# A table read four numbers at a time, the gate product first in a pass, and the expert stages of layer 2 one block apart

**Profile.** The page is one execution under the profiler, slowest core; times in us unless marked ns, Lnnn a source line. Parts: engine busy times, 40 slices in busy tenths (PEclk is TensorE's granted clock), DMA queues, the critical chain, the costliest instruction groups (busy, mean ns, idle before and its releaser), DMA issues.

```text
span 999.1 us, 17482 instructions
## 1 busy us (share of the span) xinstructions
PE 848.2 (85%) x5237; PEld 672.9 (67%) x5237; DVE 575.8 (58%) x1679; ACT 363.3 (36%) x1007; POOL 390.7 (39%) x411
## 2 busy tenths in 40 slices
PE   2999998931999999467468988979988989999997
PEld 1787776720788888467357777859545667777786
DVE  5647888470567767287458877852354443444243
ACT  3434352520334444022247767812154232222221
POOL 7300628275556666575444553000047102334000
PEclk9999999975989999788779999996999998999998
DMA  9244203788545553482367775400243202332222
GB/s 354 48 158 95 75 18 107 285 242 248 177 138 154 157 158 92 169 303 79 90 138 168 161 161 133 124 1 1 98 124 108 86 12 74 104 98 73 85 69 100
DMA packets 67244, 126.49 MB, mean 127 GB/s; under 512 B 20004, under 2 KB 49085, under 8 KB 64515
## 3 DMA queue, kind: packets, MB, share of 16 engines
q1 hardware_dynamic: 45407, 74.42, 24.5%
q0 software_dynamic: 20960, 48.76, 17.3%
q10 hardware_dynamic: 788, 2.19, 0.8%
HBM read 87.39 MB, written 43.30 MB: 131 GB/s over the span
## 4 chain that ended last, share of the span: by engine, by line
PE 31%; DMA 8%; DVE 6%; SPq 2%; ACT 2%; issue 1%; POOL 0%; DVEq 0%; POOLq 0%; ACTq 0%
PE ps L462 9%; PE ps L744 5%; PE ps L764 3%; DMA big<-early 2%; DMA big<-big 2%; SPq L1003 2%; DMA early<-newblk,new_i 2%; PE ps L2404 2%; PE ps L2301 1%; PE ps L2449 1%; PE ps L2343 1%; DMA big<-newblk,new_i 1%; DVE work L1869 1%; PE ps L2405 1%; DVE early L1875 1%
## 5 line engine op out<-in xcount | busy, mean ns | idle before, releaser
L834 POOL DMA_INDIRECT sent_d<-mid,slot_i x88 | 98.5, 1120 | 108.4 <-DVE mid L623 62.8
L825 POOL DMA_INDIRECT back_d<-early,mid x95 | 93.8, 987 | 59.5 <-issue 42.5
L795 DVE TENSOR_TENSOR early<-early,ps 128x96 f32<-128x96 f32 (+1 forms) x134 | 37.3, 279 | 117.9 <-ACT early L783 96.9
L764 PE MATMUL ps<-early 96*128 (+1 forms) x346 | 97.9, 384 | 0.5 <-DVE early L809 0.3
L777 ACT ACTIVATE early<-ps 128x256 f32<-128x256 f32 x134 | 51.4, 384 | 110.4 <-PE ps L734 109.1
L744 PE MATMUL ps<-big,early 128*128 x380 | 87.9, 355 | 0.5 <-issue 0.5
L496 DVE TENSOR_TENSOR hidl<-work,hidh 128x512 fp32r<-128x512 f32 (+1 forms) x56 | 38.7, 691 | 84.4 <-ACT hidh L489 84.4
L502 ACT ACTIVATE work<-ps 128x512 f32<-128x512 f32 (+1 forms) x56 | 33.4, 596 | 135.8 <-PE ps L462 135.6
L825 POOL DMA_INDIRECT back_d<-big,mid x39 | 38.4, 984 | 110.6 <-DVE big L809 108.3
L734 PE MATMUL ps<-late,mid 128*128 128x128 f32 x268 | 53.7, 283 | 29.2 <-DMA mid<-sent_d,first_i 26.9
L734 PEld LDWEIGHTS ps<-late,mid 128*128 128x128 f32 x268 | 38.7, 147 | 45.0 <-issue 26.2
(11 more groups left out here) (399 smaller groups left out, 2103.4 us busy)
## 6 DMA issues: line engine op xcount, KB each, us to landing
mid<-sent_d SPq DMA_DIRECT2D x124, 130.0 KB
big<-back_d SPq DMA_DIRECT2D x16, 512.0 KB
early<-back_d SPq DMA_DIRECT2D x16, 256.0 KB, 3.2
early<-in_w SPq DMA_DIRECT2D x3, 1024.0 KB, 11.7
big<-in_gate SPq DMA_DIRECT2D x1, 3072.0 KB, 10.8
big<-in_up SPq DMA_DIRECT2D x1, 3072.0 KB, 15.4
early<-in_gu SPq DMA_DIRECT2D x1, 2816.0 KB, 10.5
sent_d<-work SPq DMA_DIRECT2D x19, 130.0 KB, 4.4
```

Of the source, the lines that this page charges most:

```text
L764: last = nc.tensor.matmul(ps[:, 6 + j % 2, 0:D], L.hTb[j % len(L.hTb)][0:f1 - f0, h * P:(h + 1) * P], L.down[0:f1 - f0, h, bass.ds(owners[ ...
L795: nc.vector.tensor_tensor(L.hb[j % ring_h], L.sgb[j % 2], ps[:, 2 + j % 2, F:2 * F], ALU.mult)\
L825: nc.gpsimd.indirect_dma_start(out=back_d, out_offset=bass.IndirectOffsetOnAxis(ap=xblk[b % XRING][:, D:D + 1].bitcast(I32), axis=0), in_= ...
L834: nc.gpsimd.indirect_dma_start(out=sent_d, out_offset=bass.IndirectOffsetOnAxis(ap=L.slot_i[:, i:i + 1], axis=0), in_=L.rows[c][:, t, n, : ...
```

**Timings so far.**

- median of 3 runs (lowest to highest): 1002.88 us (999.45 to 1003.88)
- the profiled execution's own time: 1000.88 us
- its span: 999.1 us
- PE busy: 848.2 us (85%)
- PEld busy: 672.9 us (67%)
- DVE busy: 575.8 us (58%)
- POOL busy: 390.7 us (39%)
- ACT busy: 363.3 us (36%)
- layer 2's block stage, first transposition to last scatter's start: 244.30 to 405.57 us
- layer 4's gate products, first and last start: 824.2 to 920.6 us

**Computes.**

```python
routing_weights = jax.nn.softmax(router_logits, axis=-1)
top_k_weights, top_k_indices = jax.lax.top_k(routing_weights, TOP_K)
top_k_weights = top_k_weights / top_k_weights.sum(axis=-1, keepdims=True)
...
gate_up = jnp.einsum('TD,EDF->TEF', x, gate_up_proj)
g, u = jnp.split(gate_up, 2, axis=-1)
gated = u * jax.nn.silu(g)
next_states = jnp.einsum('TEF,EFD->TED', gated, down_proj)
next_states = (next_states * router_weights[..., None]).sum(axis=1)
```

**Patch.** Three things are done. The owner of a block (TensorE) and its start row (SyncE) are loaded from the table for four blocks at once instead of for each block. In a pass of TensorE the gate product stands ahead of the transposition, and waits that another wait in the same pass already covers are left out. The lag of layer 2 goes from 2 to 1.

```diff
--- before.py
+++ after.py
@@ -159,7 +159,7 @@
 L1.pieces = [(c, 0, TPC) for c in range(NCH - 1)] + [(NCH - 1, 0, 2), (NCH - 1, 2, TPC)]
 L3.pieces = [(c, 0, TPC) for c in range(NCH)]
 L1.gathered, L3.gathered = FIRSTS, 0
-L1.lag, L3.lag = 2, 1
+L1.lag, L3.lag = 1, 1
 assert RC3 == L3.RW and (E3 * F3) % P == 0
 
 
@@ -720,23 +720,18 @@
             banks = ps[:, 2:4, :] if kind == "q" else ps[:, 0:2, :]
             return banks.rearrange("p b (t n) -> p (b t) n", n=2 * KW)
 
+        def four_values(words, engine, most):
+            return nc.values_load_multi_w_load_instructions(words, engines=[engine], min_val=0, max_val=most,
+                                                            skip_runtime_bounds_check_because="the table holds values within these bounds")[1]
+
         def pe_block(pe, L, b, owners):
 
             F, NB, lag = L.F, L.NB, L.lag
-            if b < NB:
-                if b < L.gathered:
-                    pe.wait_ge(s[GOT_FIRST[b][0]], GOT_FIRST[b][1])
-                else:
-                    pe.wait_ge(s["into%d" % (b % AHEAD)], L.into0[b % AHEAD] + 16 * (b // AHEAD + 1))
-                if b >= 2:
-                    pe.wait_ge(s["turn_sb"], L.b0 + b - 1)
-                for k in range(KD):
-                    last = nc.tensor.transpose(ps[:, b % 2, k * P:(k + 1) * P], xblk[b % XRING][:, k * P:(k + 1) * P],
-                                               ident)
-                last.then_inc(s["turn_ps"], 1)
-            if lag <= b < NB + lag:
+            ahead = lag <= b < NB + lag
+            if ahead:
                 j = b - lag
-                owners[j] = pe.value_load(L.table_i[1:2, j:j + 1], min_val=0, max_val=L.E - 1)
+                if j % 4 == 0:
+                    owners.update(enumerate(four_values(L.table_i[1:2, j:j + 4], mybir.EngineType.PE, L.E - 1), j))
                 pe.wait_ge(s["turn_sb"], L.b0 + j + 1)
                 if j >= 2:
                     pe.wait_ge(s["prod_sb"], L.b0 + j - 1)
@@ -746,9 +741,22 @@
                                             L.gu[:, :, k, bass.ds(owners[j] * F, F)],
                                             start=(k == 0), stop=(k == KD - 1))
                 last.then_inc(s["pair_ps"], 1)
-            if 2 * lag <= b < NB + 2 * lag:
+            if b < NB:
+                if b < L.gathered:
+                    pe.wait_ge(s[GOT_FIRST[b][0]], GOT_FIRST[b][1])
+                else:
+                    pe.wait_ge(s["into%d" % (b % AHEAD)], L.into0[b % AHEAD] + 16 * (b // AHEAD + 1))
+                if b >= 2 and not (ahead and lag <= 2):
+                    pe.wait_ge(s["turn_sb"], L.b0 + b - 1)
+                for k in range(KD):
+                    last = nc.tensor.transpose(ps[:, b % 2, k * P:(k + 1) * P], xblk[b % XRING][:, k * P:(k + 1) * P],
+                                               ident)
+                last.then_inc(s["turn_ps"], 1)
+            turning = 2 * lag <= b < NB + 2 * lag
+            if turning:
                 j = b - 2 * lag
-                pe.wait_ge(s["prod_sb"], L.b0 + j + 1)
+                if not (ahead and lag == 2):
+                    pe.wait_ge(s["prod_sb"], L.b0 + j + 1)
                 if j >= 2:
                     pe.wait_ge(s["hturn_sb"], L.b0 + j - 1)
                 for h, (f0, f1) in enumerate(L.parts):
@@ -757,7 +765,8 @@
                 last.then_inc(s["hturn_ps"], 1)
             if b >= 3 * lag:
                 j = b - 3 * lag
-                pe.wait_ge(s["hturn_sb"], L.b0 + j + 1)
+                if not (turning and lag == 2):
+                    pe.wait_ge(s["hturn_sb"], L.b0 + j + 1)
                 if j >= 2:
                     pe.wait_ge(s["out_sb"], L.b0 + j - 1)
                 for h, (f0, f1) in enumerate(L.parts):
@@ -809,15 +818,17 @@
                 nc.vector.tensor_scalar(L.ob[j % ORING], ps[:, 6 + j % 2, 0:D], xblk[j % XRING][:, D + 1:D + 2], None,
                                         ALU.mult).then_inc(s["out_sb"], 1)
 
-        def sp_block(sp, L, b):
+        def sp_block(sp, L, b, starts):
 
             if b >= L.gathered + AHEAD:
                 sp.wait_ge(s["turn_ps"], L.turn0 + b - AHEAD + 1)
             if b >= XRING:
                 j = (b - XRING) % ORING
                 sp.wait_ge(s["gone%d" % j], L.gone0[j] + 16 * ((b - XRING) // ORING + 1))
-            r = sp.value_load(L.table_i[0:1, b:b + 1], min_val=0, max_val=SPARE1)
-            sp.dma_start(xblk[b % XRING], sent_d[bass.ds(r, P), :]).then_inc(s["into%d" % (b % AHEAD)], 16)
+            if b not in starts:
+                g = b - b % 4
+                starts.update(enumerate(four_values(L.table_i[0:1, g:g + 4], mybir.EngineType.SP, SPARE1), g))
+            sp.dma_start(xblk[b % XRING], sent_d[bass.ds(starts[b], P), :]).then_inc(s["into%d" % (b % AHEAD)], 16)
 
         def pool_block(pool, L, b):
 
@@ -972,8 +983,9 @@
             sp.wait_ge(s["cond"], 32)
             for name in ("sent", "sent_late"):
                 sp.wait_ge(s[name], NCH * HALF_SENT)
+            starts = {}
             for b in range(FIRSTS, NBK):
-                sp_block(sp, L1, b)
+                sp_block(sp, L1, b, starts)
                 if b == XRING:
                     sp.dma_start(mid[:, 4160:5696], a["l2w"][:, 0:1536]).then_inc(s["wqkv"], 16)
                     sp.dma_start(raw3, a["raw3"]).then_inc(s["raw3"], 16)
@@ -1021,8 +1033,9 @@
             sp.wait_ge(s["filled"], 16 * (E1 + E3 + 1))
             for j in range(3):
                 sp.wait_ge(s["sent3%d" % j], FIRST3[j] + SENT3 * len(range(j, NCH, 3)))
+            starts = {}
             for b in range(NB3):
-                sp_block(sp, L3, b)
+                sp_block(sp, L3, b, starts)
 
             def store(c):
                 sp.wait_ge(s["merged"], c + 1)
```

**Outcome.** Slower: a run takes 1.1% more time than it did.

The kernel became slower: 1013.13 us median of 10 runs (1010.18 to 1015.46) against 1001.45 us (997.97 to 1005.50) for the kernel before in the same measurement, a ratio of 1.0108 with a 95% interval of 1.0087 to 1.0129. That is 11.7 us, and it lies above the range that was given.

The account below looks back on a forecast made before the run. TensorE was taken to set the pace in layer 2's block stage; +5 to 6 us for the loop, -4 for the drain and -1 for layer 4 made about +1 us, no change: 1004 us, range 995 to 1012.

Parts of the forecast that it names:

- The loop: Layer 2's block stage: product 0.75, transposition to copy 0.42, copy 0.38, latency 0.12 us; pass about 1.6 to 1.67 us.
- the last 43 passes: End of layer 2's block stage: the longer pass was to cost 3.4 to 6.4 us there.
- the term for the passes before those: Earlier passes of layer 2's block stage, slower already: the longer pass was to cost perhaps 1 to 2 us.
- the sum: Whole kernel: +5 to 6, -4 and -1 us, together about +1 us, so no change.
- The table's load: TensorE's gate product in layer 2: about 0.1 us a pass, paid once in four passes; some 8 us over 95 blocks.
- the new wait: TensorE's wait for ScalarE's copy in layer 2's pass: the saved table load was to vanish into it.
- The drain: Layer 2, last product to last scatter's start, 8.31 us: two fewer scatters and an earlier product give back about 4 us.
- Layer 4: Fourth layer's block stage: lag 1 already, the longer down product hides the copy; a gain of 1 us.

**Why the prediction was wrong: the right loop, too cheaply priced.**

The measured outcome has one main cause. With the stages one block apart and the gate product first in a pass, layer 2's pass became a loop through two engines: product (0.75 us), transposition of the next block until ScalarE's copy starts (0.42), copy (0.39), signal and weight load (0.13), together 1.69 us, where the kernel before took 1.56 us on the mean; its block stage grew from 161.3 to 170.7 us. TensorE's own work in a pass is 1.42 us: that is the pass of the kernels in which the profile shows TensorE waiting for nothing. Taking away either the distance of one block or the new order opens the loop: with the lag back at 2, or with the transposition back in front, the pass fell to 1.42 us (from block 53 on) and the kernel to 0.99 of the time before, while the copy done twice lengthened each pass by just the 0.28 us of the second copy.

- **The loop** was foreseen, with its terms: 0.75, 0.42, 0.38 and 0.12 us, from rows of the kernel before. They add up to 1.67 us; measured 1.69. The prediction then let the pass range down to 1.6 us, as though the copy's signal might cost next to nothing, though the only row with such a wait had 0.12 us. In the last 43 passes the loss was put at 3.4 to 6.4 us; the trace shows 6.6 us in the 41 passes from the transposition of block 53 to the last, above the upper end.
- **The step that failed is the term for the passes before those**, put at 1 to 2 us because these passes "were slower already". The trace shows 7.2 us there: 3.7 us up to the transposition of block 17 (counted from 0) and 3.5 us from it to block 53. From block 17 to 53 that reason held for two passes of the kernel before: they took 3.44 and 2.78 us at a granted clock of 0.50, behind a wait of 2.36 us for a block's load. The other 34 of these 36 passes took 1.51 us each, no more than the later ones (1.53 us), and the loop's 1.69 us cost 6.2 us there; that the kernel after kept a granted clock of 1.00 in this part and had no such two passes brought the loss down to 3.5 us. In the opening, before block 17, the first three passes ran the loop at a granted clock of 0.50, with 2.62 us a pass: they took 7.9 us instead of 6.3. And the sum took 5 to 6 us for the loop's cost where its own two terms add up to 4.4 to 8.4; the trace has 13.8.
- **The table's load** was taken as about 0.1 us a pass, saved in three passes of four, and 8 us in all. Done alone, the load by four brought the pass from block 53 on from 1.53 to 1.42 us, so the 0.1 us was right, but every pass gained it and not three of four. The stage became 161.3 - 147.7 = 13.6 us shorter, of which about 3.2 us are the two passes of the kernel before at a granted clock of 0.50, which the kernel with this load did not have; the kernel went to 0.9899 of the time before (0.9865 to 0.9933), about 12 us. That the saving vanishes into the new wait was right: with the loads one by one again, the kernel after took as long as with four (1013.11 against 1013.13 us).
- **The drain** was put at 4 us; the last scatter starts 6.94 us behind the last transposition instead of 11.25, 4.3 us less. Right.
- **Layer 4** was to give 1 us and gave nothing: its pass is 2.49 us before and after, because the down product of 0.87 us stands between the transposition and the next product (with each copy done twice the pass was still 2.50 us), and the load by one hid there already (with the load by four alone the pass was 2.49 us too). The 2.5 us that the profiled execution lost in this stage is not the order's alone: the kernel after with nothing but layer 2's lag put back to 2, its code for layer 4 the same, went from the first to the last gate product in 95.6 us, the kernel before in 95.5. In the kernel after, the granted clock was still 0.50 from 837.12 to 843.32 us and 0.74 in the next 5.93 us; in that other kernel it was 0.67 and then 1.00.

The sum by the trace for layer 2 is 3.7 + 3.5 + 6.6 - 4.3 = 9.5 us, where 1 to 2 us were forecast for it. What of the median's 11.7 us lies beyond that is not settled: single executions lie up to 5.3 us apart in the kernel after and 7.5 us in the kernel before.

The load and the wait cost the product the same 0.1 us. Where it waits for the copy, its weight load starts with it (341.51 against 341.52 us in the kernel after) and the product takes 0.75 us, as in the kernel before behind a load of the table; where the load by four alone was put in, the weight load runs 0.11 us ahead (327.76 against 327.87 us) and the product takes 0.65 us. The Trainium skill, page "TensorE: Matmul & The Clock Gate", section "Step-by-step: what each phase is for", says that the engine pulls a weight load ahead of matmuls in flight; the trace agrees, by these 0.11 us. By the Trainium skill, page "TensorE: Matmul & The Clock Gate", section "LDWEIGHTS (loading the stationary operand)", a load of 128 columns takes 128 / 1.2 = 107 ns, an estimate. The trace records 190 ns (median) for such a load of the product, and the measurement decides: the 0.10 us between the two products is near the estimate, but no run shows that it is the length of one load.

A load of the table for each block does not always cost the 0.1 us: in the kernel before, seven passes shortly behind the two slow ones (281.89 to 291.81 us) took 1.42 us with it. Why is not settled.

**What to carry to other kernels.**

When stages of several blocks are folded into one loop body, write down for each product what it waits for, and where in the order of the engine the source of that stands: distance in blocks and order in the pass act together, and only the pair (one block apart, product ahead of the transposition) closed the loop here. Price the loop as a floor for every pass, at the latency that a row shows and not at zero, and set it against the engine's own work in a pass; a saving on that engine is worth nothing below the floor. And do changes apart: the load by four alone brought the kernel to 0.990 of the time before, and the new order and distance that came with it turned that into 1.011.

**What the runs showed of the hardware.**

A load of four numbers from SBUF into TensorE's registers took 335 ns, one of a single number 303 ns (medians): three numbers more cost 32 ns. And a load of 0.30 us for each block did not cost a pass 0.30 us but about 0.1 (1.53 against 1.42 us from block 53 on), the head start of the product's weight load. That matmuls issued earlier covered the rest is likely, but no run shows it by itself.
